# Wider x rows in DRAM and a two-pass half tile in a three-layer interaction kernel

## The edit

On the host, x_rows becomes an array of blocks [chunk, load, 128 partitions, 4 tiles, 512], every row written out once per partition. A 1 MB load then reads one contiguous block, where before it read 16 rows of 8 KB eight times each. In layers 1 and 2, the weights of tile 19 keep their high part in rows 0 to 63, and rows 64 to 127 of wh are overwritten with the low part by one more VectorE instruction per layer. The tile's products are rounded and split as those of any split tile, and TensorE makes two passes of 128 rows: wh with zh and wh with zl. ScalarE's three and GpSimd's two instructions on the half group become one each.

```diff
@@ -113,7 +113,7 @@
     for _t in range(TILES[_layer]):
         _v, _p, _n = MIX[_layer][_t // GROUP]
         assert _v + _p + _n == tiles_of(_layer, _t // GROUP)
-        assert _v + _p - (_layer > 0 and _t // GROUP == HALF // GROUP) <= 2 - STEP[_layer, _t // GROUP] % 2
+        assert _v + _p <= 2 - STEP[_layer, _t // GROUP] % 2
         _to = SPLIT if _t % GROUP < _v + _p else NATIVE
         _to[_layer, _t] = len(_to)
 
@@ -125,6 +125,8 @@
 W_LOADS = 2
 SPLIT_GROUPS = {layer: sum(v + p > 0 for v, p, _ in MIX[layer]) for layer in MIX}
 
+W_PARTS = {layer: SPLIT_GROUPS[layer] + (layer > 0) for layer in MIX}
+
 
 def cin_kernel(nc, x3_rows, xr_rows, x_rows, w0a, w0b, w1, w1n, w2, w2n, b, ident_dram, out):
     with ExitStack() as ctx:
@@ -145,7 +147,6 @@
             pass
         zl = sb("zl", [P, RING, GROUP, B], F32R)
         zh = sb("zh", [P, RING // 2 * 3, B], F32R)
-        zh_half = {n: sb(f"zh_half{n}", [P, B], F32R) for n in (1, 2)}
         wh = sb("wh", [P, len(SPLIT), L], F32R)
         wl = sb("wl", [P, len(SPLIT), L], F32R)
         wn = sb("wn", [P, len(NATIVE), L], F32)
@@ -179,7 +180,6 @@
         group_used = sem("group_used")
         h_ready = {1: sem("h1_ready"), 2: sem("h2_ready")}
         acc_read = {n: sem(f"acc{n}_read") for n in (0, 1, 2)}
-        before_half = {n: sem(f"before_half{n}") for n in (1, 2)}
 
         added01, added2 = sem("added01"), sem("added2")
         turned, out_ready, out_done = sem("turned"), sem("out_ready"), sem("out_done")
@@ -195,11 +195,7 @@
             x_loads = TILES[1] // wide
 
             def load_x(chunk, par, q):
-
-                src = x_rows[chunk, :, wide * q, :]
-                src = bass.AP(tensor=src.tensor, offset=src.offset, ap=[[TILES[1] * B, 16], [0, P // 16], [1, wide * B]])
-                sp.dma_start(xb[par][:, wide * q:wide * (q + 1), :].rearrange("p t n -> p (t n)"),
-                             src).then_inc(x_in[par][q], 16)
+                sp.dma_start(xb[par][:, wide * q:wide * (q + 1), :], x_rows[chunk, q, :, :, :]).then_inc(x_in[par][q], 16)
 
             def load_shifted(chunk, q):
                 t0, t1 = wide * q, min(wide * (q + 1), TILES[0])
@@ -219,7 +215,7 @@
                     if first:
 
                         split = 1 if g < TAIL else 2
-                        sp.wait_ge(w_split[split], SPLIT_GROUPS[split])
+                        sp.wait_ge(w_split[split], W_PARTS[split])
                     elif g < TAIL:
                         sp.wait_ge(z_made, groups_over(i - 1, STEP[2, g]))
                     else:
@@ -270,6 +266,12 @@
 
                 for g in groups:
                     v, p, _ = MIX[layer][g]
+                    if layer and g == HALF // GROUP:
+
+                        at = SPLIT[layer, HALF]
+                        dve.tensor_tensor(wh[H:P, at, :], stage[H:P, stage_at[layer] + HALF, :],
+                                          wh[H:P, at, :].bitcast(F32), ALU.subtract).then_inc(w_split[layer], 1)
+                        p = 1
                     if v + p:
                         at = SPLIT[layer, GROUP * g]
                         s0 = stage_at[layer] + GROUP * g
@@ -384,12 +386,6 @@
                 if not (isinstance(i, int) and groups_over(i, s) <= RING):
                     act.wait_ge(group_used, groups_over(i, s) - RING)
                 act.wait_ge(z_made, groups_over(i, s))
-                if layer and g == HALF // GROUP:
-
-                    act.activation(zh[:, zh_at(slot), :], z[:, slot, 0, :], ACT.Copy)
-                    act.activation(zh_half[layer][H:P, :], z[H:P, slot, 1, :], ACT.Copy)
-                    act.activation(zl[0:H, slot, 1, :], z[0:H, slot, 1, :], ACT.Copy).then_inc(zh_ready, 1)
-                    return
                 src = zv[0:rw, 0:k, :] if v else z[0:rw, slot, 0:k, :]
                 act.activation(zh[0:rw, zh_at(slot):zh_at(slot) + k, :], src, ACT.Copy).then_inc(zh_ready, 1)
 
@@ -476,15 +472,6 @@
                 if p == 0:
                     return
                 pool.wait_ge(zh_ready, rounded_over(i, s))
-                if layer and g == HALF // GROUP:
-                    pool.tensor_tensor(zl[:, slot, 0, :], z[:, slot, 0, :], zh[:, zh_at(slot), :].bitcast(F32),
-                                       ALU.subtract).then_inc(before_half[layer], 1)
-
-                    pool.wait_ge(before_half[layer], i + 2 - layer)
-                    pool.tensor_tensor(zl[H:P, slot, 1, :], z[H:P, slot, 1, :], zh_half[layer][H:P, :].bitcast(F32),
-                                       ALU.subtract).then_inc(pool_split, 1)
-                    pool.wait_ge(pool_split, pool_over(i, s))
-                    return
                 hi = zh[0:rw, zh_at(slot):zh_at(slot) + p, :]
                 pool.tensor_tensor(zl[0:rw, slot, 0:p, :], z[0:rw, slot, 0:p, :], hi.bitcast(F32),
                                    ALU.subtract).then_inc(pool_split, 1)
@@ -548,7 +535,7 @@
                     if not (number and before_it < 1):
                         pe.wait_ge(acc_read[layer], before_it)
                     if number and i == (-1 if layer == 0 else 0):
-                        pe.wait_ge(w_split[layer], SPLIT_GROUPS[layer])
+                        pe.wait_ge(w_split[layer], W_PARTS[layer])
                         if layer == 0:
                             pe.wait_ge(w0_native, sum(ly == 0 for ly, _ in NATIVE))
                         else:
@@ -556,7 +543,7 @@
 
                 def depth(t):
 
-                    return min(PAIR_ROWS, F * SHIFTS - PAIR_ROWS * t) if layer == 0 else min(P, F * H - P * t)
+                    return min(PAIR_ROWS, F * SHIFTS - PAIR_ROWS * t) if layer == 0 else P
 
 
                 order = [*range(v + p, n), *range(v + p)]
@@ -573,10 +560,11 @@
                         terms = [(wn[0:d, NATIVE[layer, t], :], z[0:d, slot, k, :])]
                     else:
                         at = SPLIT[layer, t]
+                        hi, lo = zh[0:d, zh_at(slot) + k, :], zl[0:d, slot, k, :]
                         if layer and t == HALF:
-                            terms = [(wh[:, at, :], zl[:, slot, k, :]), (wl[0:H, at, :], zl[0:H, slot, k, :])]
+
+                            terms = [(wh[:, at, :], hi), (wh[:, at, :], lo)]
                         else:
-                            hi, lo = zh[0:d, zh_at(slot) + k, :], zl[0:d, slot, k, :]
                             terms = [(wh[0:d, at, :], hi), (wl[0:d, at, :], hi), (wh[0:d, at, :], lo)]
                     for m, (w, zz) in enumerate(terms):
                         mm = pe.matmul(acc[layer][:], w, zz, start=first and k == order[0] and m == 0,
@@ -624,7 +612,10 @@
         x3_rows[:, at] = xd
         for t in range(TILES[0]):
             xr_rows[:, at, t] = xd[:, (np.arange(F) + 3 * t + j) % F]
-    x_rows = np.repeat(np.stack([xd[:, 0:F:2], xd[:, [*range(1, F, 2), F - 1]]], axis=1), 8, axis=1)
+    wide = XLOAD * GROUP
+    x_rows = np.stack([xd[:, 0:F:2], xd[:, [*range(1, F, 2), F - 1]]], axis=1)
+    x_rows = x_rows.reshape(D, 2, TILES[1] // wide, wide, B).transpose(0, 2, 1, 3, 4)
+    x_rows = np.repeat(x_rows, H, axis=2)
     w0 = np.ascontiguousarray(inputs["L0_rec_W0"])
     w0a = np.zeros((P, TILES[0], L), w0.dtype)
     w0b = np.zeros((P, TILES[0], L), w0.dtype)
```

## What the kernel has to compute

```python
def _cin(x, Ws, bs):                        # x [512, 39, 16]
    F0 = x.shape[1]                         # 39
    h = x
    outs = []
    n = len(Ws)                             # 3 layers of L = 128
    for i, (W, b) in enumerate(zip(Ws, bs)):
        L = W.shape[-1]
        Fk = h.shape[1]                     # 39, then 64, 64
        Wr = W.reshape(F0, Fk, L)
        z = jnp.einsum('bfd,bgd->bfgd', x, h)
        cur = jax.nn.relu(jnp.einsum('bfgd,fgl->bld', z, Wr) + b[None, :, None])
        if i != n - 1:
            h = cur[:, :L // 2]
            direct = cur[:, L // 2:]
        else:
            direct = cur
        outs.append(direct)
    return jnp.concatenate(outs, axis=1).sum(-1)
```

## Where the time went without the edit

| What | Value |
|---|---|
| median of 3 runs | 612.52 us |
| profiled execution | 611.49 us, span 609.7 us, granted clock 0.99 |
| PE busy | 573.0 us, 94% |
| DVE busy | 538.9 us, 88% |
| POOL busy | 530.9 us, 87% |
| ACT busy | 415.3 us, 68% |
| PE's share of the chain that ended last | 87% |
| DMA | 122.41 MB, mean 201 GB/s; queue q1 78.3% of the 16 engines' span |
| xb load, 1024 KB, 80 times | median 13.6 us to landing |
| xr load, 1024 KB, 16 times | median 8.9 us to landing |
| ACT on a split pair, 128x1024 (from z) | mean 1056 ns |
| ACT on the half group: L389, L390, L391 | mean 633, 628, 630 ns |
| POOL on a split pair, 128x1024 | mean 2405 ns |
| POOL on the half group: L480, L484 | mean 1304, 1283 ns |

### Profiler output for the unedited kernel

One profiled execution on the slowest core, in us unless ns is written; L12 is line 12 of the kernel. 1 busy time (PEld: TensorE's weight loads), 2 busy tenths in 40 slices (PEclk: granted clock), 3 DMA queues, 4 the chain that ended last, 5 costly groups with the idle time before them and its releaser, 6 DMA issues.

```text
span 609.7 us, 7826 instructions
## 1 busy us (share of the span) xinstructions
PE 573.0 (94%) x2040; PEld 381.4 (63%) x2040; DVE 538.9 (88%) x494; ACT 415.3 (68%) x585; POOL 530.9 (87%) x355
## 2 busy tenths in 40 slices
PE   0677999999999999999999999999999999999996
PEld 0444666666666666666666666666666666666653
DVE  4669998989989898998989899998989999898872
ACT  2547686676768677576867767685766768586662
POOL 0355998989989998999999899999989999898984
PEclk9989999999999999999999999999999999999999
DMA  9999999998996959698795959779595978950001
GB/s 331 224 280 264 253 250 273 229 271 200 268 213 148 285 126 284 128 285 189 169 277 128 284 130 285 171 205 267 120 284 128 285 157 229 234 133 9 1 1 34
DMA packets 20127, 122.41 MB, mean 201 GB/s; under 512 B 2320, under 2 KB 2960, under 8 KB 7568
## 3 DMA queue, kind: packets, MB, share of 16 engines
q1 hardware_dynamic: 19824, 121.32, 78.3%
q10 hardware_dynamic: 288, 0.92, 0.4%
HBM read 121.70 MB, written 0.52 MB: 200 GB/s over the span
## 4 chain that ended last, share of the span: by engine, by line
PE 87%; DMA 6%; ACT 2%; DVE 2%; POOL 1%; issue 1%; SPq 1%; DVEq 0%; ACTq 0%; POOLq 0%
PE acc L582 87%; DMA xb<-in_x_rows 5%; DVE z L305 1%; DMA x<-in_x_rows 1%; ACT zh L394 1%; POOL zl L484 0%; POOL zl L480 0%; DVE wl L276 0%; POOL zl L489 0%; SPq L237 0%; ACT h_in L404 0%; ACT zl L391 0%; ACT zh L389 0%; DVE zv L305 0%; ACT zh_half L390 0%
## 5 line engine op out<-in xcount | busy, mean ns | idle before, releaser
L489 POOL TENSOR_TENSOR zl<-z,zh 128x512 fp32r<-128x512 f32 (+3 forms) x256 | 411.3, 1640 | 65.3 <-ACT zh L394 60.8
L582 PE MATMUL acc<-zh,wh 128*128 128x512 f32 (+1 forms) x528 | 289.9, 549 | 31.6 <-DVE zl L313 21.2
L305 DVE TENSOR_TENSOR z<-xb,h_in 128x1024 f32<-128x1024 f32 x256 | 301.6, 1214 | 8.5 <-DMA xb<-in_x_rows 5.2
L394 ACT ACTIVATE zh<-z 128x512 fp32r<-128x512 f32 (+3 forms) x256 | 191.9, 760 | 74.4 <-DVE z L305 68.0
L582 PE MATMUL acc<-zl,wh 128*128 128x512 f32 (+1 forms) x560 | 216.9, 397 | 0.0
L582 PE MATMUL acc<-zh,wl 128*128 128x512 f32 (+1 forms) x528 | 209.8, 397 | 0.0
L582 PE MATMUL acc<-z,wn 128*128 128x512 f32 (+2 forms) x384 | 201.3, 606 | 0.0
L582 PEld LDWEIGHTS acc<-zh,wh 128*128 128x128 f32 (+1 forms) x528 | 100.4, 190 | 105.2 <-issue 59.8
L582 PEld LDWEIGHTS acc<-zh,wl 128*128 128x128 f32 (+1 forms) x528 | 100.7, 191 | 59.6 <-issue 46.1
L582 PEld LDWEIGHTS acc<-zl,wh 128*128 128x128 f32 (+1 forms) x560 | 106.2, 190 | 24.8
L313 DVE TENSOR_TENSOR zl<-zv,zh 128x1024 fp32r<-128x1024 f32 (+1 forms) x80 | 98.0, 1225 | 17.7 <-ACT zh L394 15.1
(11 more groups left out here) (25 smaller groups left out, 127.8 us busy)
## 6 DMA issues: line engine op xcount, KB each, us to landing
xb<-in_x_rows SPq DMA_DIRECT2D x80, 1024.0 KB, 13.6
xr<-in_xr_rows SPq DMA_DIRECT2D x16, 1024.0 KB, 8.9
xr<-in_xr_rows SPq DMA_DIRECT2D x16, 768.0 KB, 7.9
x<-in_x_rows SPq DMA_DIRECT2D x16, 256.0 KB, 7.5
xb<-in_w SPq DMA_DIRECT2D x2, 1280.0 KB, 19.4
out<-z SPq DMA_DIRECT2D x1, 512.0 KB, 3.0
xb<-in_w0a ACTq DMA_DIRECT2D x1, 448.0 KB, 4.6
xb<-in_w0b ACTq DMA_DIRECT2D x1, 448.0 KB, 7.9
```

Source lines behind the costliest of these rows:

```text
L305: dve.tensor_tensor(to, xs[0:rw, t0:t0 + n, :], h[layer][0:rw, :].unsqueeze(1).to_broadcast([rw, n, B]), ALU.mult).then_inc(z_made, 1)
L394: act.activation(zh[0:rw, zh_at(slot):zh_at(slot) + k, :], src, ACT.Copy).then_inc(zh_ready, 1)
L489: pool.tensor_tensor(zl[0:rw, slot, 0:p, :], z[0:rw, slot, 0:p, :], hi.bitcast(F32), ALU.subtract).then_inc(pool_split, 1)
L582: mm = pe.matmul(acc[layer][:], w, zz, start=first and k == order[0] and m == 0, stop=last and k == order[-1] and m == len(terms) - 1)
```

## On the chip

New time over old: 0.974, so faster.

The kernel after takes 596.75 us (596.11 to 597.51) beside 612.65 us before in the same runs; the ratio is 0.974 with a 95% interval of 0.9722 to 0.9757. That is 15.9 us less, 2.4 us more than forecast and inside the range of 595.5 to 603.5.

What follows compares the result with a forecast made beforehand. It took TensorE to bound the steady state and loads the start. It wrote 612.5 - 8.6 + 1 - 4 - 1.5 + 0.6 = 599.0 us, range 595.5 to 603.5.

Steps and rivals of the forecast that it cites:

- the TensorE term: Steady state: the half tile's 64-row pass costs TensorE 0.27 us each, 32 times, so removing it saves 8.6 us.
- 1 us for waits of VectorE and GpSimd: Steady state: VectorE's and GpSimd's slack shrinks to 2 us, so waits may take back gain; 1 us left for that.
- the loads to gain 4 us: Start: faster x loads remove VectorE's 5.25 us wait and most of TensorE's 4.14, 4 us; nothing in the steady state.
- the shorter half group of ScalarE and GpSimd: Start and tail, where its latency is exposed: about 1 us off each, 1.5 us together.
- two more weight subtractions: Start: two added subtractions on VectorE cost about 0.6 us.
- The rival: x loads: eight times as many distinct bytes read slower, at 160 GB/s, ending near 655 us; chance of slower 0.03.

## Looking back

### Why the prediction was right in its direction and size, and where its terms were off

The main cause of the measured gain is the row count of one matmul. The half tile's second pass had 64 rows in a stream of 128-row passes, and TensorE, which is busy for all of the steady part, lost 0.40 us to it each time. With only that pass widened to 128 rows, on the kernel before and with nothing else changed, the kernel took 600.34 us beside 613.38. With the pass cut back to 64 rows in the changed kernel, the chunk went from 34.41 back to 35.22 us and the kernel to 608.84.

- The forecast wrote the sum 612.5 - 8.6 + 1 - 4 - 1.5 + 0.6 as 599.0; it is 600.0. The measured time lies 3.3 us below what its terms give.
- The forecast put the TensorE term at 8.6 us, from 0.97 - 0.70 = 0.27 us for each of 32 half tiles. The mechanism was right and the term was mis-sized: it measures 32 x 0.40 = 12.8 us, by the fall of 0.80 us per chunk with two half tiles. The 0.27 was taken up to the start of the next native matmul. The disturbance goes on behind it: the split tile after the native one starts 0.56 us later where it otherwise starts 0.45 us later. The Trainium skill, page "TensorEngine Tiling (Array Packing)", section "Tiling Modes", says that changing the tiling mode drains TensorE, and lists 64-row and 128-row modes. By that rule the trace agrees as far as it goes: the 64-row pass starts 0.32 us after its forerunner and the 128-row pass behind it 0.42 us later, where ordinary passes start 0.23 us apart. That these waits are such a drain no run here shows.
- It held back 1 us for waits of VectorE and GpSimd in the shorter period. That step failed: in a 34 us stretch after the change TensorE is busy for 34.00, VectorE for 32.33 and GpSimd for 32.46, and the chunk is as short (34.41 us) as with the wider pass alone (34.43). Nothing was given back there.
- It expected the loads to gain 4 us, all in the start, and nothing in the steady state. That is right in place, and in size within the noise: with the new host array and loads alone the kernel took 607.96 us, 5.4 less by the medians and 2.8 to 5.9 by the interval of the ratio, still with 35.21 us per chunk. The rate went from 221 to 421 GB/s and VectorE's 5.25 us wait is gone. The reason is the repeated source rows and not the order of reading: with distinct rows read in pieces 40 KB apart a 1 MB load lands in 6.8 us, against 6.7 for the contiguous block and 13.6 before.
- It credited 1.5 us to the shorter half group of ScalarE and GpSimd (it wrote about 1 us for each of the start and the tail, and 1.5 together), and charged 0.6 us for two more weight subtractions. Here the forecast failed, in the start. The quicker ScalarE work let GpSimd start its half group sooner (at 41.30 us instead of 42.38 with the old half group and the new loads), at the very time when VectorE subtracts weights of layer 2, and two such subtractions then took 3.58 us together; with the old half group and the new loads their counterpart took 0.61 us. With GpSimd's two instructions cut short there, they took 0.61 us again and the kernel 591.97 us, a gain that also holds shorter waits of TensorE for GpSimd and a higher granted clock. Against the old half group with the new loads VectorE lost 2.2 us over this weight work: 3.0 in that pair and 0.3 for an added subtraction (0.29 us each, as the 0.6 for two had it), less 1.1 in the next pair, which took 0.61 us where it had taken 1.68. The Trainium skill, page "SBUF — State Buffer", section "Who interferes with whom", says that a VectorE instruction with two SBUF inputs contends with a GpSimd instruction that reads SBUF. The trace agrees: the subtractions have both inputs in SBUF, and the last was over 0.15 us after GpSimd's instruction. In the tail the shorter latency did help: 53.5 us against 54.0 with only the rows of the pass changed, 0.5 us where 1 was expected from it.
- The rival, that eight times as many distinct bytes would be read more slowly, at some 160 GB/s, did not come: they are read at 421.

The two large terms, each from a kernel of its own, are 13.0 us for the rows of the pass and 5.4 for the loads, 18.4 together by the medians (12.8 and 4.4 by the ratios). The whole change brought 15.9. So 2.5 us are missing by the medians and 1.3 by the ratios, and both lie within the intervals of the terms. Two pairs of kernels that differ only in how the half group and its weights are split point the same way: with the old loads and the wide pass the new split is 3.0 us slower (603.37 against 600.34), with the new loads and the 64-row pass 0.9 us (608.84 against 607.96). The collision is a cause that the timelines show; how much of this loss it makes, beside TensorE's clock in the start, is open. The total came out near by luck: by the medians the terms on TensorE, its waits and the loads gave 4.4 + 1.0 + 1.4 = 6.8 us more than forecast, the half group and the subtractions 3.4 less. That leaves 3.4 us, and the slip in the sum hid 1.0 of them.

### What to carry to other kernels

On a saturated TensorE, cost a pass of another row count up to the point where the starts are back at their old distances, not only up to the next instruction; if the spare rows can hold something harmless or useful, keep all passes at 128 rows. Where one row is wanted on many partitions, compare the rate of a load that repeats its source with one of the same size that does not. When an engine off the critical path gets faster, look at what its next instruction then runs beside: here GpSimd moved onto VectorE's subtractions in the start, and one pair of them took 3.58 us instead of 0.61.

### What the runs showed of the hardware that was not expected

- Loads of 1 MB that read 16 rows of 8 KB eight times each moved 221 GB/s with the DMA engines full; with 128 distinct rows of 8 KB, adjacent or 40 KB apart, 419 to 421 GB/s.
- A pass of 64 rows among 128-row passes cost 0.39 us beyond an ordinary one. Passes of 117 and of 78 rows did not. The native tile of 78 rows starts 0.23 us after the 117-row pass before it and the next tile 0.46 us later (307.83, 308.06, 308.52), as around native tiles of 128 rows, and its two weight loads follow the load before with no idle time, as this row of TensorE's timeline before shows.

```profile
307.83 0.42 PEld L582 LDWEIGHTS acc<-z,wn 78*128 78x128 f32 x2
```

- Two weight subtractions of VectorE, 0.61 us together when alone, took 2.28 and 1.37 us beside two GpSimd instructions back to back. In the steady part, where VectorE has one operand in PSUM, it multiplies in 1.21 us while GpSimd is busy 32.46 of 34 us.
- TensorE's granted clock in the start differs from kernel to kernel. In the kernel after it fell to 0.69 over 10 us, a mixture of the two levels (1.2 and 2.4 GHz), soon after an idle stretch of 2.63 us, and passes started 0.43 us apart (53.25 to 53.68) instead of 0.23. With GpSimd's instructions cut short it stayed at 1.00 after 3.01 us idle, so an idle stretch of this length does not settle it.
